# Entry, last head and ffn stage of a gated cross-attention layer: other engines and other orders

**Profiler page.** The page is one execution under the profiler, slowest core; times in us unless marked ns, Lnnn a source line. Parts: engine busy times, 40 slices in busy tenths (PEclk is TensorE's granted clock), DMA queues, the critical chain, the costliest instruction groups (busy, mean ns, idle before and its releaser), DMA issues. The chain is left out here.

```text
span 886.5 us, 17912 instructions
## 1 busy us (share of the span) xinstructions
PE 858.2 (97%) x5008; PEld 760.9 (86%) x5008; DVE 617.3 (70%) x1308; ACT 468.7 (53%) x1291; POOL 656.9 (74%) x610
## 2 busy tenths in 40 slices
PE   5999999997999999999999999999999999999797
PEld 4788888886989898998989898989899898989675
DVE  6787777664776857676757667586767685768464
ACT  5333443345746556564647474655646464746652
POOL 5787788758878778687877787876868686876770
PEclk9999999998999999999999999999999999999899
DMA  8668667465755637464646565474646465652502
GB/s 237 157 178 202 157 157 198 130 169 108 151 97 125 121 110 136 103 134 100 133 103 130 109 136 104 115 132 111 124 107 135 96 135 105 134 131 53 153 13 84
DMA packets 436621, 113.26 MB, mean 128 GB/s; under 512 B 407152, under 2 KB 411248, under 8 KB 436592
## 3 DMA queue, kind: packets, MB, share of 16 engines
q1 hardware_dynamic: 436592, 112.90, 56.5%
HBM read 77.20 MB, written 35.65 MB: 127 GB/s over the span
## 5 line engine op out<-in xcount | busy, mean ns | idle before, releaser
L1034 PE MATMUL bank<-wvT,ctxT 128*128 128x256 f32 x1536 | 186.9, 283 | 0.0
L1034 PEld LDWEIGHTS bank<-wvT,ctxT 128*128 128x128 f32 x1536 | 185.5, 192 | 0.0
L1034 PE MATMUL bank<-xT,wqT 128*128 128x512 f32 x768 | 180.9, 391 | 0.0
L1034 PEld LDWEIGHTS bank<-xT,wqT 128*128 128x128 f32 x768 | 143.9, 189 | 29.5 <-POOL wqT L608 0.2
L1034 PE MATMUL bank<-woT,attnT 128*128 128x512 f32 x720 | 168.1, 392 | 0.0
L1034 PEld LDWEIGHTS bank<-woT,attnT 128*128 128x128 f32 x720 | 135.5, 190 | 27.5
L826 ACT ACTIVATE scores_area<-scores_area,neg_max 128x128 f32<-128x128 f32 x256 | 99.8, 391 | 47.0 <-DVE neg_max L1301 42.8
L1328 DVE STREAM_TRANSPOSE rows<-scores_area 128x512 f32<-128x512 f32 x64 | 43.4, 696 | 88.9 <-POOL scores_area L603 82.5
L660 POOL TENSOR_TENSOR kT<-kept_area,kT 128x512 fp32r<-128x512 f32 x64 | 81.7, 1302 | 21.9 <-ACT kT L859 21.9
L1135 PE MATMUL bank<-tT,kw 128*128 128x512 f32 x384 | 92.0, 392 | 0.6 <-DVE tT L1350 0.6
L594 POOL TENSOR_TENSOR scores_area<-mask_add,pos 128x1024 f32<-128x1024 bf16 x32 | 69.7, 2179 | 25.3 <-DVE scores_area L1292 22.6
(11 more groups left out here) (113 smaller groups left out, 1663.7 us busy)
## 6 DMA issues: line engine op xcount, KB each, us to landing
keys<-staged SPq DMA_DIRECT2D x64, 256.0 KB, 3.1
kept_area<-keys SPq DMA_DIRECT2D x32, 512.0 KB, 4.0
blocked_probs<-rows SPq DMA_DIRECT2D x64, 256.0 KB, 2.0
pT_f<-blocked_probs SPq DMA_DIRECT2D x256, 64.0 KB, 2.7
raw<-in_L_xattn_w_k SPq DMA_DIRECT2D x64, 128.0 KB, 3.3
raw<-in_L_xattn_w_q SPq DMA_DIRECT2D x64, 128.0 KB, 3.2
raw<-in_L_xattn_w_v SPq DMA_DIRECT2D x64, 128.0 KB, 3.1
raw<-in_L_xattn_w_out SPq DMA_DIRECT2D x128, 64.0 KB, 2.5
```

Source lines behind the costliest of these rows:

```text
L1034: last = nc.tensor.matmul(bank, stationary[s], moving[t], start=(m == 0), stop=(m == n - 1))
```

**Starting point.**

| what | value |
|---|---|
| time, median of 3 runs | 890.04 us |
| the profiled execution's own time, beside its span | 888.33 us, 886.5 us |
| TensorE (PE) busy | 858.2 us, 97% |
| VectorE (DVE) busy | 617.3 us, 70% |
| ScalarE (ACT) busy | 468.7 us, 53% |
| GpSimd (POOL) busy | 656.9 us, 74% |
| DMA | 113.26 MB, mean 128 GB/s |

**Computes.**

```python
def xattn(hidden, ctx, mask, position_bias, ln_weight, w_q, w_k, w_v, w_out):
    x = rmsnorm(hidden, ln_weight)
    h_q, h_k, h_v = x @ w_q.T, ctx @ w_k.T, ctx @ w_v.T      # 32 heads of 128
    score = where(mask, einsum('bqhd,bkhd->bhqk', h_q, h_k) + position_bias, -inf)
    score = where(mask, softmax(score), 0)
    attn = einsum('bhqk,bkhd->bqhd', score, h_v)
    return hidden + attn @ w_out.T

def ffn(x, weight, weight_scale, bias):
    return x @ (weight * weight_scale).T + bias

x = x + tanh(g_xattn) * xattn(layernorm(x), ctx_4096, ...)
x = x + tanh(g_ffn) * ffn(layernorm(x), ...)
```

**Change tried.** In the entry, the low halves of the keys of the first head of pair 1 and of two value weights are made by VectorE instead of GpSimd, and the order of VectorE's work there changes with it. In the epilogue, the last head's probabilities no longer go by way of DRAM: TensorE transposes them into two banks (steps "PT"), ScalarE and VectorE split these into halves, and four output projections instead of two follow behind the last head's attention. In the ffn stage the first row block is turned one step sooner, and the orders of VectorE and ScalarE are others.

```diff
--- before.py
+++ after.py
@@ -123,13 +123,13 @@
 
 
 
-    TAIL = [("LO", b) for b in range(7)] + [("YT", 0), ("LO", 7)]
+    TAIL = [("LO", b) for b in range(6)] + [("YT", 0), ("LO", 6), ("LO", 7)]
     for b in range(1, B):
         TAIL += [("YT", b), ("F", b - 1)]
     TAIL += [("F", B - 1)]
     EPILOGUE = (PROJECTIONS[:12] + [("TF", j) for j in range(C)] + PROJECTIONS[12:]
-                + [("O", 0), ("O", 1)] + quarters("LA", 0) + [("O", b) for b in range(2, 6)]
-                + quarters("LA", 1) + [("O", 6), ("O", 7)])
+                + [("O", 0), ("O", 1)] + quarters("LA", 0) + [("PT", 0), ("PT", 1), ("O", 2), ("O", 3)]
+                + quarters("LA", 1) + [("O", b) for b in range(4, B)])
 
 
     ENTRY_UNITS = [("TQ", 0, 0), ("TV", 0, 0), ("TV", 1, 0), ("TQ", 1, 0),
@@ -348,6 +348,8 @@
             four = bank.rearrange("p (c n) -> p c n", c=C)
             if kind == "TF":
                 return [t[:, :, n * P:(n + 1) * P] for t in wfT] + [four]
+            if kind == "PT":
+                return [t[:, n * HB:(n + 1) * HB, :] for t in pT] + [four]
             if kind == "V":
                 return [t[:, 2 * n:2 * n + 2, :] for t in v] + [bank.rearrange("p (b n) -> p b n", b=2)]
             assert kind == "Q"
@@ -565,10 +567,9 @@
             sp.dma_start(raw[:, 0:4, :], x[0:4].rearrange("b p d -> p b d")).then_inc(x_again_landed[0], 16)
             sp.wait_ge(bank_full, epi.done(("S", 1, 3)))
             sp.dma_start(last_rows[:, 0:2, :], x[6:8].rearrange("b p d -> p b d")).then_inc(x_again_landed[2], 16)
-            transpose_blocks(PAIRS - 1, 1)
             sp.wait_ge(w_transposed, epi_units.done(("TP", 1, 1)))
             sp.dma_start(raw[:, 4:6, :], x[4:6].rearrange("b p d -> p b d")).then_inc(x_again_landed[1], 16)
-            sp.wait_ge(pT_ready, 2 * H)
+            sp.wait_ge(pT_ready, 2 * (H - 1))
             sp.dma_start(bias_row, ffn_bias.partition_broadcast(P)).then_inc(bias_landed, 16)
             for b in range(B):
                 sp.wait_ge(finished, b + 1)
@@ -686,12 +687,11 @@
             normalize_probs(0)
             weight_lo(entry_units, ("TQ", 0, 1))
             normalize_probs(1)
-            keys_lo_of(0, 1)
             transposed_probs_lo(0, 0)
             transposed_probs_lo(0, 1)
             add_bias_and_mask(0, 32, entry.done(("S", 1, 3)))
-            weight_lo(entry_units, ("TV", 0, 1))
-            weight_lo(entry_units, ("TV", 1, 1))
+
+            pool.wait_ge(k_ready, 4 + 2)
             keys_lo_of(1, 1)
 
             with pool.Fori(0, LOOPS) as i:
@@ -742,14 +742,11 @@
                 pool.wait_ge(x_again_landed[(0, 0, 0, 0, 1, 1, 2, 2)[b]], 16)
                 nc.gpsimd.tensor_tensor(acc[:, b, :], acc[:, b, :], x_again[b], ALU.add).then_inc(x1_started, 1)
 
-            start_x1(0)
-            transposed_probs_lo(H - 1, 0)
-            transposed_probs_lo(H - 1, 1)
-            for b in range(1, 4):
+            for b in range(3):
                 start_x1(b)
             for j in range(B // 2):
                 attention_lo(("LA", 1, j), H - 1)
-            for b in range(4, B):
+            for b in range(3, B):
                 start_x1(b)
             pool.wait_ge(tanh_ready, 1)
             pool.wait_ge(bias_landed, 16)
@@ -906,8 +903,8 @@
             split_hi(entry, ("V", 1))
             keys_hi(0, 1)
             transposed_probs_hi(0, 0, None)
+            split_hi(entry, ("V", 2))
             transposed_probs_hi(0, 1, None)
-            split_hi(entry, ("V", 2))
             split_hi(entry, ("V", 3))
             weight_hi(entry_units, ("TV", 0, 1), entry.done(("V", 3)))
             weight_hi(entry_units, ("TV", 1, 1), entry.done(("V", 3)))
@@ -962,9 +959,9 @@
             split_hi(epi, ("V", 0))
             exps(H - 1, [1])
             split_hi(epi, ("V", 1))
-            for half in range(2):
-                transposed_probs_hi(H - 2, half, epi.done(("A", 1, 2 * half + 1)))
+            transposed_probs_hi(H - 2, 0, epi.done(("A", 1, 1)))
             split_hi(epi, ("V", 2))
+            transposed_probs_hi(H - 2, 1, epi.done(("A", 1, 3)))
             split_hi(epi, ("V", 3))
             weight_hi(epi_units, ("TP", 0, 1), epi.done(("V", 3)))
             weight_hi(epi_units, ("TP", 1, 1), epi.done(("V", 3)))
@@ -975,13 +972,12 @@
                 nc.scalar.activation(acc[:, b, :], acc[:, b, :], ACT.Copy,
                                      scale=tanhs[:, 0:1]).then_inc(acc_gated, 1)
 
-            gate_acc(0)
-            for half in range(2):
-                transposed_probs_hi(H - 1, half, epi.done(("LA", 0, 2 * half + 1)))
-            for b in range(1, 6):
+            split_hi(epi, ("PT", 0))
+            split_hi(epi, ("PT", 1))
+            for b in range(3):
                 gate_acc(b)
             attention(epi, "LA", 1)
-            for b in range(6, B):
+            for b in range(3, B):
                 gate_acc(b)
 
             def tail_std(b):
@@ -1011,12 +1007,14 @@
             for b in range(3):
                 tail_std(b + 1)
                 tail_rows(b)
+            tail_std(4)
+            tail_rows(3)
             for b in range(B):
                 split_y_hi(b)
-                if 1 <= b <= 4:
-                    tail_std(b + 3)
-                if b + 3 < B:
-                    tail_rows(b + 3)
+                if b + 5 < B:
+                    tail_std(b + 5)
+                if b + 4 < B:
+                    tail_rows(b + 4)
 
         @block.tensor
         def _(pe):
@@ -1074,11 +1072,13 @@
 
             def attend(part, step, head, i=0):
                 kind, s, j = step
-                pe.wait_ge(evacuated, part.fillable(step, *([("V", j)] if kind == "LA" else []), i=i))
+                operands = {"LA0": [("V", j)], "LA1": [("PT", j // 2)]}.get(f"{kind}{s}", [])
+                pe.wait_ge(evacuated, part.fillable(step, *operands, i=i))
                 if kind == "A" and s == 0:
 
                     pe.wait_ge(evacuated, part.first_step - 3 + j + i * len(part.steps))
-                pe.wait_ge(pT_ready, 2 * head + j // 2 + 1)
+                if (kind, s) != ("LA", 1):
+                    pe.wait_ge(pT_ready, 2 * head + j // 2 + 1)
                 for b in (2 * j, 2 * j + 1):
                     last = two_pass(banks[part.bank(step)][:, (b % 2) * 2 * P:(b % 2 + 1) * 2 * P],
                                     both(v, lambda t: t[:, b, s * P:(s + 1) * P]),
@@ -1219,11 +1219,17 @@
                 project_out(epi, ("O", b), attnT, woT)
             for j in range(B // 2):
                 attend(epi, ("LA", 0, j), H - 2)
-            for b in range(2, 6):
+            for half in range(2):
+                step = ("PT", half)
+                pe.wait_ge(evacuated, epi.fillable(step))
+                pe.wait_ge(probs_ready, 2 * (H - 1) + half + 1)
+                transpose_chunks(banks[epi.bank(step)],
+                                 lambda c: probs[:, half * HB + c, :]).then_inc(bank_full, 1)
+            for b in range(2, 4):
                 project_out(epi, ("O", b), attnT, woT)
             for j in range(B // 2):
                 attend(epi, ("LA", 1, j), H - 1)
-            for b in range(6, B):
+            for b in range(4, B):
                 project_out(epi, ("O", b), attnT, woT)
             pe.wait_ge(w_ready, epi_units.done(("TP", 1, 1)))
 
@@ -1492,12 +1498,20 @@
             invert_sums(1, 0)
             split_lo(entry, ("V", 1))
             invert_sums(1, 1)
-            block_probs(1, 0)
-            split_lo(entry, ("V", 2))
-            block_probs(1, 1)
-            split_lo(entry, ("V", 3))
             transpose_weights(entry_units, ("TV", 0, 1), 128)
             transpose_weights(entry_units, ("TV", 1, 1), 128)
+            for half in range(2):
+                landed, hi, lo = key_half(0, half)
+                dve.wait_ge(k_hi_ready, 4 + half + 1)
+                nc.vector.tensor_tensor(lo, landed, hi.bitcast(F32), ALU.subtract).then_inc(k_ready, 1)
+            block_probs(1, 0)
+            block_probs(1, 1)
+            split_lo(entry, ("V", 2))
+            for s in range(2):
+                _, flat, hi, lo = weight_unit(entry_units, ("TV", s, 1))
+                dve.wait_ge(w_hi_ready, entry_units.done(("TV", s, 1)))
+                nc.vector.tensor_tensor(lo, flat, hi.bitcast(F32), ALU.subtract).then_inc(w_ready, 1)
+            split_lo(entry, ("V", 3))
 
 
             with dve.Fori(0, LOOPS) as i:
@@ -1572,9 +1586,7 @@
             invert_sums(H - 1, 0)
             split_lo(epi, ("V", 1))
             invert_sums(H - 1, 1)
-            block_probs(H - 1, 0)
             split_lo(epi, ("V", 2))
-            block_probs(H - 1, 1)
             split_lo(epi, ("V", 3))
             transpose_weights(epi_units, ("TP", 1, 1), 128 * PAIRS)
             def add_gated(b):
@@ -1589,11 +1601,13 @@
                 accumulate(epi, ("O", b))
             for j in range(B // 2):
                 sum_attention(epi, ("LA", 0, j), H - 2)
```

(33 more changed lines are left out.)

**Predicted.** TensorE was taken to set the pace, with its idle and slow time at the kernel's two ends going straight into the time: 890.0 - 6.5 - 5.4 + 0.5, about 878.7 us; likeliest 879 us, range 874 to 885.

**Effect.** Run time went down by 1.2%.

The kernel after takes 878.28 us, the median of four runs (877.20 to 879.49), against 890.22 us for four runs of the kernel before. The ratio is 0.9884 with a 95% interval of 0.9863 to 0.9904: faster by 1.2%.

A forecast was written before the change was run, and what follows sets the result against it.

The forecast's parts named there:

- the two large terms: Gains of 6.5 us in the entry and 5.4 us at the last head.
- all three terms: Entry gain of 6.5 us, last head gain of 5.4 us, ffn stage loss of 0.5 us.
- What bounds the kernel: TensorE, busy 97% of the span, sets the pace; idle or slow time at the kernel's two ends goes straight into the time.
- Last head: Epilogue: about 7.3 us lost by DRAM waits and slower clock, less transposes and a wait for halves; gain 5.4 us.
- The loss there by the low clock: Last head: behind 4.9 us of DRAM waits, 12 matmuls take 4.62 us, not 2.91; with attention steps, about 7.3 us altogether.
- both costs: Last head: eight added transposes, 1.2 us, and a wait of about 0.7 us for the halves.
- The forecast wait of 0.7 us: Last head: an added wait of about 0.7 us for the halves, counted against the gain.
- Entry: Loop's start: 7.6 us lost by waits for queries' low halves and low clock; all but one expected back, 6.5 us.
- GpSimd is rid of some 5 us of work and the weights are turned earlier: Entry: the reason given for expecting all but one of the 7.6 us back, a gain of 6.5 us.
- The ffn stage: Ffn stage: 3.1 us of waits on rows' low halves move to earlier rows without shrinking; loss of 0.5 us.
- The way to no gain: VectorE becomes last releaser in the entry, gaps and low clock stay; ffn stage loses 5 us; ends at about 890 us.

**Why the prediction was right, and where its terms were off.**

The forecast was 879 us, the measurement 878.28. The mechanisms of the two large terms held, but all three terms were off: by the two profiles the gain differed from the forecast by -2.3 us in the entry, +2.0 at the last head and +1.1 in the ffn stage, with 1.7 us of loss on top that was not forecast (a later start of the entry and a longer loop, 0.85 each); that these nearly cancel is luck. (The terms as written add up to 878.6, not 878.7.)

**What bounds the kernel.** It was said that TensorE sets the pace and that only its idle and slow time at the two ends counts. That held: its idle time fell from 28.3 to 19.2 us and its busy time from 858.2 to 856.8, with the span 10.5 us shorter.

**Last head: right in its mechanism, too small by 2.0 us.** This is the main cause of the measured gain, 7.41 of the 10.5 us: TensorE transposes the last head's probabilities itself, where it had waited for them on their way through DRAM and then ran at a low clock. The forecast was 5.4 us; the stage from the first output projection of the epilogue to the first of the last head went from 23.14 to 15.73 us, 7.41 less, and with this part of the change alone the kernel took 882.53 us against 888.61 beside it. TensorE had idled 5.10 us in that stage (23.14 less 18.04 busy), and now has no idle time in it. The loss there by the low clock was put at 2.4 us; it was more like 3.1: 18.04 us busy before, against 15.73 less the 0.80 of the transposes after. And both costs were too high. The eight transposes were put at 1.2 us from a row of 0.60 us for four, but in the trace of the kernel before the next matmul starts 0.36 us after the first of the four (852.12 to 852.48); the eight hold TensorE for 0.80 us, start to start. The forecast wait of 0.7 us for the halves of the transposed probabilities never came: two projections stand in between, and TensorE has no gap there. Two runs bear the mechanism out. With the way through DRAM kept but extra matmuls in the waits, the clock stayed full and the 12 projections behind took 2.91 us, not 4.62: that part is the clock. With that way kept and all the other projections moved ahead of the wait, the kernel took 1.0005 of the time before: 2.6 us of the wait stayed, and 3.2 us came behind the attention, with the low clock after it. So the order alone does nothing without the shorter way; whether the shorter way needs the new order was not run.

**Entry: right in sign, too large by 2.3 to 3.3 us.** The forecast was 6.5 us, of 7.6 that TensorE was thought to lose there by two waits for low halves of the queries and the low clock behind them. The stretch from the loop's first query projection to the second head's first attention step fell by 4.18 us, from 22.69 to 18.51, and the loop up to its second round's output projections was 0.84 us longer; with this part alone the kernel took 885.46 us against 888.61, 0.9964 [0.9944, 0.9983]. The step that failed is "GpSimd is rid of some 5 us of work and the weights are turned earlier": GpSimd did lose two pairs of subtractions of some 2.5 us each, but the sum has no term for the same work on VectorE, which it took to be idle. The four subtractions have both operands in SBUF, and together took 6.1 us beside GpSimd, the keys' at 1.79 us each; when GpSimd was made to wait until the keys were done, those took 0.67. The two on keys lie where VectorE had idled before (5.00 us), but the two on weights, 2.56 us, stand shortly before VectorE's turns of the next weights. So these turns began 7.24 us into the entry (213.74 less 206.50), where before they had begun 7.97 us into it (213.62 less 205.65), and the first scores came only 0.74 us sooner; what else the entry gained lies behind them, 1.79 us by the second wait (2.03 to 0.24) and the rest by the clock: 0.94 in the 24 projections behind the scores (6.67 to 5.73) and about 0.95 in the scores, which the forecast put at 1.5, less a new wait of 0.24. In the timelines, first VectorE's turn in the kernel before and then the chain in the kernel after:

```profile
213.62 0.71 DVE L1277 STREAM_TRANSPOSE weight_f<-raw 128x512 f32<-128x512 f32 x1 [1.47 <-POOL wvT L608]
```

```profile
210.65 2.56 DVE L1513 TENSOR_TENSOR wvT<-weight_f,wvT 128x512 fp32r<-128x512 f32 x2
...
213.74 1.29 DVE L1283 STREAM_TRANSPOSE weight_f<-raw 128x512 f32<-128x512 f32 x2
...
214.56 0.63 ACT L779 ACTIVATE woT<-weight_f 128x512 fp32r<-128x512 f32 x1 [5.18 <-DVE weight_f L1283]
215.09 0.58 ACT L771 ACTIVATE qT<-bank 128x512 fp32r<-128x512 f32 x1
...
215.70 0.69 DVE L1276 TENSOR_TENSOR qT<-bank,qT 128x512 fp32r<-128x512 f32 x1 [0.67 <-ACT qT L771]
```

ScalarE's copy of the queries stands in its program behind its copy of a weight, which waits for VectorE's turn; so the queries, long finished by TensorE, wait for a weight that they don't need. With the weights' subtractions cut to one column in 128, turns and scores both came 0.89 us sooner: the chain is that one. How much of the wait would go if the two engines did not meet at all is open. And a shorter entry need not bring more: in that run the entry fell by another 0.97 us, to 17.54, but a wait of 1.44 us formed in the loop, and by the second round's output projections 0.64 us more had gone by than in the kernel after. In front of that wait ScalarE stands 2.61 us for probabilities that come back from DRAM (2.00 in the kernel after, 0.58 before), the same way round that the change takes out of the last head.

The Trainium skill, page "SBUF — State Buffer", section "SBUF: two separate sides", says that VectorE and GpSimd share a pair of ports as an exclusive lock, which a VectorE instruction with two SBUF inputs needs against a GpSimd one that reads SBUF, and that whichever starts first has it for its whole instruction while the other blocks entirely. By that rule even a small instruction would be held up for long, and the trace agrees: one of four elements in each partition took 1.33 us beside GpSimd (its neighbour 0.35), while one of 512 took 0.67 alone.

**The ffn stage: right in its mechanism, wrong in its sign by a little.** It was said that TensorE's waits for low halves of the rows move to earlier rows without shrinking, at a loss of 0.5 us. They did move: before, four products waited, the third to the sixth; after, the first three, by 0.62, 0.85 and 0.84 us. But three waits cost 2.3 us where four had cost 3.1, and the stage is 0.6 us shorter.

**The way to no gain.** The prediction's strongest way to no gain had VectorE as the last releaser in the entry, with the gaps and the low clock kept, and the ffn stage 5 us longer. The first half came true in part: VectorE's low halves still hold up TensorE for 1.93 us, where it was 3.25, but the granted clock of the stretch went from 0.85 to 1.00. The second did not, as that stage got shorter.

**What to carry to other kernels.**

Look for the places where the pacing engine waits for a long way round (here VectorE, DRAM and back), and let that engine do the step itself if it has been idle for longer than the step takes: 0.80 us of transposes took the place of 5.1 us of idle time and some 3 us at a low clock. When work is handed from GpSimd to VectorE, price it by a row with the same operands, in SBUF or in PSUM, and with the other engine at work beside it. Follow a gain into the stretch behind it, which may take it back. And a total that comes out right says little of its terms: cut both traces at the same steps and check each one.

**What the runs showed of the hardware that was not expected.**

A VectorE subtraction of 128 x 512 with both operands in SBUF took 0.67 us with GpSimd idle and 1.79 us with GpSimd at work, and GpSimd paid too: two of its subtractions took 3.00 us there, and 2.55 when VectorE was kept out of their way. One with an operand in PSUM took 0.69 us with GpSimd at work. One of four elements in each partition, both operands in SBUF, took up to 1.33 us there.

The same wait did not always cost the same clock. Behind the wait of 1.9 us for the queries in the entry, with the same instructions ahead of it, the granted clock stayed at 1.00 in the profile of the whole change and fell with the entry's part alone (0.91 over the stretch), which made the same 24 projections 5.73 us long in one and 6.91 in the other. The granted clock has two levels, 1.2 and 2.4 GHz; so a short wait in front of dense matmuls can cost 1.2 us more in one run than in another.
